# Counting edges per node in a graph layer: two one-hots per 128 edges, or narrow slots by sets of groups

### What does this kernel compute?

```python
row, col = (edge_index[0], edge_index[1])
h = jnp.concatenate([x[row], bcol[row], edge_attr], axis=1)
h = jax.nn.relu(_bn(h @ W1 + b1, g1, be1))
ssum = jax.ops.segment_sum(h, col, num_segments=x.shape[0])
cnt = jax.ops.segment_sum(jnp.ones((h.shape[0],), h.dtype), col, num_segments=x.shape[0])
agg = ssum / jnp.maximum(cnt, 1.0)[:, None]
h2 = jnp.concatenate([x, bcol, agg], axis=1)
h2 = jax.nn.relu(_bn(h2 @ W2 + b2, g2, be2))
return jax.nn.relu(h2 @ W3 + b3)
```

### Which lines change?

The one-hots of every group are dropped. A set is three groups; in a set the four tile columns have a base each, and `dst_f`, less this base, is a slot number from 0 to 31. Each count step, one per fourth group from shortly after the bases are known, compares the slot numbers of two sets with 0 to 31, lets TensorE sum the compared values over the edges into one PSUM column of 128 (4 x 32) slots per set, copies the columns of the step before, and spreads them to the nodes with one pair of one-hots per set of 128 slots. The general branch counts edge by edge in a loop of its own.

```diff
-HOT_SLOTS = 3
+COUNT_SETS = 2
+        COUNT_STEPS = ceil_div(NS, COUNT_SETS)
+        COUNT_FIRST = BACK + 1
+        COUNT_EVERY = min(4, (NG - 4 - COUNT_FIRST) // (COUNT_STEPS + 1))
+        count_at = {COUNT_FIRST + COUNT_EVERY * q: q for q in range(COUNT_STEPS + 1)}
...
-            def one_hot(g):
-                if g >= HOT_SLOTS:
-                    dve.wait_ge(s_cnt, g - HOT_SLOTS + 1)
-                r = rows(g)
-                for k in range(tiles(g)):
-                    j = GT * g + k
-                    dve.tensor_scalar(hot_hi[0:r, g % HOT_SLOTS, k, 0:NH], iota_b[0:r, 0:NH], dst_hi[0:r, j:j + 1], None, ALU.is_equal)
-                    ins = dve.tensor_scalar(hot_lo[0:r, g % HOT_SLOTS, k, :], iota_b[0:r, :], dst_lo[0:r, j:j + 1], None, ALU.is_equal)
-                ins.then_inc(s_hot, 1)
+            def count_rows(q):
+                if q:
+                    u = sets_of(q - 1)
+                    n = len(u)
+                    dve.wait_ge(s_cnt, q)
+                    dve.tensor_copy(slot_cnt[:, 0:n], ps_near[:, 0:n]).then_inc(s_slots, 1)
+                    for i, s in enumerate(u):
+                        dve.tensor_scalar(slot_row[:, i, 0:NH], iota[:, 0:NH], slot_hi[:, s:s + 1], None, ALU.is_equal)
+                if q < COUNT_STEPS:
+                    a, n = sets_of(q)[0] * SG * GT, sum(tiles_of_set(s) for s in sets_of(q))
+                    dve.tensor_tensor(near[:, 0:n, :], dst_f[:, a:a + n].unsqueeze(2).to_broadcast([P, n, SPAN]),
+                                            iota[:, 0:SPAN].unsqueeze(1).to_broadcast([P, n, SPAN]), ALU.is_equal)
+                if q == 0:
+                    ins = dve.memset(ps_near, 0.0)
+                else:
+                    dve.wait_ge(s_slots, q)
+                    dve.memset(ps_near, 0.0)
+                    for i, s in enumerate(u):
+                        ins = dve.tensor_scalar(slot_col[:, i, :], iota[:, :], slot_lo[:, s:s + 1], slot_cnt[:, i:i + 1],
+                                                ALU.is_equal, ALU.mult)
+                ins.then_inc(s_near, 1)
...
-            one_hot(0)
...
-                if g + 1 < NG:
-                    one_hot(g + 1)
                 if g in ranges:
                     ranges[g]()
+                if g in count_at:
+                    count_rows(count_at[g])
...
-            def counts(g):
-                pe.wait_ge(s_hot, g + 1)
-                r = rows(g)
-                for k in range(tiles(g)):
-                    ins = pe.matmul(ps_cnt[0:NH, 0:P], hot_hi[0:r, g % HOT_SLOTS, k, 0:NH], hot_lo[0:r, g % HOT_SLOTS, k, :],
-                                    start=(g == 0 and k == 0), stop=(g == NG - 1), skip_group_check=True)
+            def count_slots(q):
+                pe.wait_ge(s_near, q + 1)
+                if q:
+                    for i, s in enumerate(sets_of(q - 1)):
+                        ins = pe.matmul(ps_cnt[0:NH, 0:P], slot_row[:, i, 0:NH], slot_col[:, i, :],
+                                        start=(s == 0), stop=(s == NS - 1), skip_group_check=True)
+                if q < COUNT_STEPS:
+                    for i, s in enumerate(sets_of(q)):
+                        for g in groups_of(s):
+                            n = i * SG * GT + (g - s * SG) * GT
+                            k, r = GT - tiles(g), rows(g)
+                            ins = pe.matmul(ps_near[k * SPAN:, i:i + 1], near[0:r, n:n + tiles(g), :].rearrange("p t w -> p (t w)"),
+                                            one_b[0:r, 0:1], start=False, stop=(g == groups_of(s)[-1]),
+                                            skip_group_check=True)
                 ins.then_inc(s_cnt, 1)
...
-                if g >= 2:
-                    counts(g - 2)
+                if g - 2 in count_at:
+                    count_slots(count_at[g - 2])
                 if g >= 3:
                     stats(g - 3)
...
-            counts(NG - 2)
             stats(NG - 3)
-            counts(NG - 1)
             stats(NG - 2)
             stats(NG - 1)
```

More of the change, by code:

```diff
@@ L164, in build @@
         at = 3 * EW
[L165 to L168, removed]
+        near = late[:, at:at + COUNT_SETS * EB // 2].bitcast(BF16).rearrange("p (t w) -> p t w", w=SPAN)
+        at += COUNT_SETS * EB // 2
+        slot_row = late[:, at:at + COUNT_SETS * P].rearrange("p (s n) -> p s n", s=COUNT_SETS)
+        at += COUNT_SETS * P
+        slot_col = late[:, at:at + COUNT_SETS * P].rearrange("p (s n) -> p s n", s=COUNT_SETS)
+        at += COUNT_SETS * P
+        slot_hi = late[:, at:at + NS]
+        at += NS
+        slot_lo = late[:, at:at + NS]
+        at += NS
+        slot_hi_i, slot_lo_i = slot_hi.bitcast(I32), slot_lo.bitcast(I32)
+        slot_cnt = late[:, at:at + COUNT_SETS]
+        at += COUNT_SETS + COUNT_SETS % 2
         W1a = late[:, at:at + L]
@@ L178, in build @@
         at += P
-        iota_b = late[:, at:at + P // 2].bitcast(BF16)
-        at += P // 2
         assert at <= late.shape[1] and 3 * EW <= 1024 * M2_SLOTS
@@ L197, in build @@
         assert 1024 + GT * P <= EW
+        fb_hot_hi = late[:, 3 * EW:3 * EW + GE // 2].bitcast(BF16).rearrange("p (k n) -> p k n", k=GT)
+        fb_hot_lo = late[:, 3 * EW + GE // 2:3 * EW + GE].bitcast(BF16).rearrange("p (k n) -> p k n", k=GT)
         totals = mid[:, 0:2 * L]
@@ L210, in build @@
         ones = sb("ones", [P, P])
+        iota_b, one_b = sb("iota_b", [P, P], BF16), sb("one_b", [P, 2], BF16)
         eps = sb("eps", [P, 1])
@@ L260, in build @@
         assert BACK < GF
+        COUNT_STEPS = ceil_div(NS, COUNT_SETS)
+        COUNT_FIRST = BACK + 1
+        COUNT_EVERY = min(4, (NG - 4 - COUNT_FIRST) // (COUNT_STEPS + 1))
+        assert COUNT_EVERY >= 1
+        count_at = {COUNT_FIRST + COUNT_EVERY * q: q for q in range(COUNT_STEPS + 1)}
         rng = sb("rng", [P, 2 * GC])
@@ L283, in build @@
         ps_tot, ps_cnt = psum[:, 4, :], psum[:, 5, :]
+        ps_near = psum[:, 5, 2 * P:2 * P + COUNT_SETS]
         ps_fin = psum[:, 0, 0:4].rearrange("p (h v) -> p h v", h=2)
@@ L320, in build @@
         s_q = sem("s_q")
-        s_hot = sem("s_hot")
+        s_near, s_slots, s_cntmax = sem("s_near"), sem("s_slots"), sem("s_cntmax")
         s_cnt = sem("s_cnt")
@@ L356, in build @@
             sem(n) for n in ("fb_free", "fb_ld", "fb_m", "fb_e", "fb_s", "fb_pe", "fb_add", "fb_wc"))
+        fb_dst, fb_hot, fb_cnt = (sem(n) for n in ("fb_dst", "fb_hot", "fb_cnt"))
         s_n0 = sem("s_n0")
@@ L486, in _ @@
             sp.wait_ge(s_m, NG)
-            sp.wait_ge(s_cnt, NG)
+            sp.wait_ge(s_cnt, COUNT_STEPS + 1)
             sp.wait_ge(s_eam, NG)
@@ L534, in _ @@
             pool.memset(bcol[:, :], 0.0).then_inc(s_const, 1)
-            pool.wait_ge(s_const, 6)
+            pool.memset(one_b[:, :], 1.0).then_inc(s_const, 1)
+            pool.wait_ge(s_const, 7)
             pool.affine_select(out=ident[:, :], in_=ident[:, :], compare_op=ALU.not_equal, fill=1.0, base=0,
@@ L545, in _ @@
                     ).then_inc(s_xg, 16)
-            pool.wait_ge(s_const, 7)
+            pool.wait_ge(s_const, 8)
             for k in range(GT):
@@ L581, in _ @@
             pool.wait_ge(s_m, NG)
-            pool.wait_ge(s_cnt, NG)
+            pool.wait_ge(s_cnt, COUNT_STEPS + 1)
             pool.wait_ge(s_eam, NG)
@@ L612, in _ @@
                     act.dma_start(c[:, :], v.rearrange("(h p) -> p h", p=P)).then_inc(s_wp, 16)
-            act.wait_ge(s_const, 7)
+            act.wait_ge(s_const, 8)
             def chunk_tiles(c):
@@ L703, in _ @@
             windows_free(act)
-            act.wait_ge(s_cnt, NG)
+            act.wait_ge(s_cnt, COUNT_STEPS + 1)
             flag = act.alloc_register("wide_act")
@@ L777, in step @@
                 dve.wait_ge(s_v, steps[0])
-            dve.wait_ge(s_const, 7)
+            dve.wait_ge(s_const, 8)
             def ln_stats(c):
@@ L919, in windows_of_groups @@
                                              ALU.subtract, ALU.subtract)
+                    dve.tensor_scalar(slot_lo[part_k, :], base4[part_k, :, k], slot_no[part_k, 0:1], None, ALU.add)
                 main = dst_f[:, 0:FULL_S * SG * GT].rearrange("p (s i k) -> p s i k", i=SG, k=GT)
@@ L926, in windows_of_groups @@
                 dve.wait_ge(s_flag, 1)
+                step(dve.tensor_copy(slot_hi_i, slot_lo))
+                step(dve.tensor_scalar(slot_lo_i, slot_hi_i, P - 1, None, ALU.bitwise_and))
+                step(dve.tensor_scalar(slot_hi_i, slot_hi_i, P.bit_length() - 1, None, ALU.logical_shift_right))
+                dve.tensor_copy(slot_hi, slot_hi_i)
+                step(dve.tensor_copy(slot_lo, slot_lo_i))
             ranges = {CLEAR: clear_ranges, RANGE: group_destinations, RANGE + 1: group_range, TURN: turned_ranges,
@@ L929, in _, with sets_of @@
                       BACK: windows_of_groups}
-            def one_hot(g):
-                if g >= HOT_SLOTS:
-                    dve.wait_ge(s_cnt, g - HOT_SLOTS + 1)
```

(47 more changed lines are left out.)

### Where does the old version spend its time?

The page is one execution under the profiler, slowest core; times in us unless marked ns, Lnnn a source line. Parts: engine busy times, 40 slices in busy tenths (PEclk is TensorE's granted clock), DMA queues, the critical chain, the costliest instruction groups (busy, mean ns, idle before and its releaser), DMA issues.

```text
span 2851.4 us, 38975 instructions
## 1 busy us (share of the span) xinstructions
PE 2309.5 (81%) x13109; PEld 990.0 (35%) x13109; DVE 1806.8 (63%) x5121; ACT 975.3 (34%) x1601; POOL 1752.2 (61%) x1849
## 2 busy tenths in 40 slices
PE   4677767767887788778877887778769999999989
PEld 3432323322333233323332332233234444434449
DVE  6555555575555555555555555555568898988868
ACT  4422222222222222222222222222235565555646
POOL 7777777777777777777777777777732222222210
PEclk9989999889988898889989899898869999999999
DMA  9677777767777777777777777777669999999956
GB/s 290 213 244 246 244 240 243 258 217 263 247 245 244 240 245 245 244 243 240 245 244 239 246 242 248 240 243 244 230 236 346 344 343 343 337 338 341 339 192 170
DMA packets 270651, 741.15 MB, mean 260 GB/s; under 512 B 46391, under 2 KB 98661, under 8 KB 270448
## 3 DMA queue, kind: packets, MB, share of 16 engines
q1 hardware_dynamic: 189152, 525.28, 51.9%
q0 software_dynamic: 78432, 212.46, 24.8%
q10 hardware_dynamic: 2864, 0.86, 0.1%
HBM read 501.63 MB, written 236.81 MB: 259 GB/s over the span
## 4 chain that ended last, share of the span: by engine, by line
POOL 42%; PE 29%; issue 15%; DMA 10%; DVE 4%; ACT 0%; POOLq 0%; DVEq 0%
POOL sums L567 39%; PE psum L1324 7%; PE psum L1343 6%; DMA sums<-P_d,late 5%; PE psum L1230 5%; DMA late<-m_d 4%; POOL sums L542 3%; PE psum L1184 2%; PE psum L1409 2%; PE psum L1354 2%; DVE sums L973 2%; PE psum L1285 1%; DVE late L1014 1%; PE psum L1197 1%; PE psum L1310 1%
## 5 line engine op out<-in xcount | busy, mean ns | idle before, releaser
L567 POOL DMA_INDIRECT sums<-P_d,late x1581 | 1498.7, 948 | 481.8 <-issue 466.5
L1230 PE MATMUL psum<-late,sums 128*128 128x512 f32 x1660 | 953.8, 701 | 383.1 <-DVE sums L973 371.5
L973 DVE TENSOR_TENSOR sums<-psum,sums 128x1024 f32<-128x1024 f32 x396 | 483.3, 1221 | 896.7 <-DMA sums<-P_d,late 865.8
L655 ACT ACTIVATE sums<-sums 128x1024 f32<-128x1024 f32 x416 | 438.8, 1055 | 1468.8 <-DVE sums L973 1418.8
L1230 PEld LDWEIGHTS psum<-late,sums 128*128 128x128 f32 x1660 | 313.6, 210 | 982.2 <-DVE sums L973 585.5
L1014 DVE TENSOR_TENSOR late<-late,psum 128x1024 f32<-128x1024 f32 x416 | 493.1, 1213 | 42.4 <-DMA late<-m_d 38.3
L1184 PE MATMUL psum<-sums,ones 128*32 128x512 f32 x830 | 463.1, 642 | 0.4 <-ACT sums L655 0.4
L1185 PE MATMUL psum<-sums,ones 128*32 128x512 f32 x830 | 462.9, 641 | 0.0
L1186 PE MATMUL psum<-sums,ones 128*32 128x512 f32 x830 | 462.8, 641 | 0.0
L1187 PE MATMUL psum<-sums,ones 128*32 128x512 f32 x830 | 462.7, 641 | 0.0
L937 DVE TENSOR_SCALAR late<-late 128x128 bf16<-128x128 bf16 x1661 | 444.6, 277 | 0.0
(11 more groups left out here) (189 smaller groups left out, 1913.0 us busy)
## 6 DMA issues: line engine op xcount, KB each, us to landing
m_d<-sums SPq DMA_DIRECT2D x415, 512.0 KB
late<-m_d SPq DMA_DIRECT2D x415, 512.0 KB, 5.5
sums<-in_ea_main SPq DMA_DIRECT2D x103, 512.0 KB
sums<-P_d,late POOLq DMA_INDIRECT x1581
P_d<-sums SPq DMA_DIRECT2D x24, 512.0 KB, 3.2
nodes<-in_x SPq DMA_DIRECT2D x24, 256.0 KB, 6.7
late<-in_x SPq DMA_DIRECT2D x24, 256.0 KB, 3.1
out<-late SPq DMA_DIRECT2D x24, 256.0 KB, 2.5
```

Source lines behind the costliest of these rows:

```text
L567: pool.indirect_dma_start(out=m_s[s][0:r, k * L:(k + 1) * L], out_offset=None, in_=P1_d, in_offset=bass.IndirectOffsetOnAxis(ap=idx[0:r, G ...
L655: act.activation(q_s[g % Q_SLOTS][0:r, 0:w], m_s[g % M_SLOTS][0:r, 0:w], ACT.Square).then_inc(s_q, 1)
L973: dve.tensor_tensor(m_s[s][0:r, 0:w], ps_m[place_m[g]][0:r, 0:w], m_s[s][0:r, 0:w], ALU.add).then_inc(s_m, 1)
L1230: ins = pe.matmul(ps_m[place_m[g]][:, 2 * i * L:2 * (i + 1) * L], ea[:, i * P:(i + 1) * P], W1c[:, :], start=True, stop=g not in xg_no, sk ...
```

### How long did it take before?

| | before |
|---|---|
| median of the runs | 2851.12 us |
| the profiled execution, time | 2853.33 us |
| its span | 2851.4 us |
| busy: TensorE, VectorE, ScalarE, GpSimd | 2309.5, 1806.8, 975.3, 1752.2 us |
| share of GpSimd in the chain that ended last | 42% |
| share of TensorE in it | 29% |
| share of issue, of DMA, of VectorE in it | 15%, 10%, 4% |

### Did it help?

The kernel needs nearly the same time, 0.22% more.

The changed kernel takes 2856.73 us, the median of 38 runs, beside 2848.92 us for the kernel before in 38 runs of its own. The ratio is 1.0022, 95% interval 1.0017 to 1.0028: slower by about 6 us (the two medians lie 7.8 us apart). The profiled execution has a span of 2855.7 us, against 2851.4 us before.

A forecast was written before the change was run, and what follows sets the result against it. GpSimd's back-to-back gathers were taken to bound the first pass; removed and added work off their path summed to 0 for the pass, with 0.5 us allowed at its end: no change, 2850.5 us, range 2845 to 2856.

The forecast's parts named there:

- GpSimd's gathers bound the first pass: First pass: GpSimd issues 1581 row gathers without a hole, 1.25 us each or 1,976 us, over a stretch of 1,979 us.
- a short burst on VectorE costs nothing: Count steps beside the first pass's gathers: seven sum-buffer slots absorb a 3 us burst, so added VectorE work costs 0.
- the removed one-hots cost nothing: First pass: the 3,322 small VectorE compares taken away, about 882 us of overlapping busy time, lie off the gathers' path.
- The way to faster: First pass: VectorE compares lengthen gathers, 60 us between median and minimum, time 2,791 us; faster by over 0.2%, chance 0.10.
- The way to slower: First pass: TensorE's clock falls, slots free late, 12 us at 0.3 us a step, time 2,863 us; slower, chance 0.07.
- The sum: Whole change: total effect on the first pass, put at 0, with 0.5 us allowed at its end.

### Why was the prediction wrong?

The forecast was no change, at 2850.5 us, because no VectorE or TensorE work lies on the gathers' path. Measured were 2856.73 us against 2848.92 us before.

- **That GpSimd's gathers bound the first pass was right.** They run without a hole before (1581 of them in 1,979 us) and after, and idle time between them stayed at 482 us though VectorE's busy time fell by 410 us.
- **The step that failed: a short burst on VectorE costs nothing, since seven slots stand between it and GpSimd.** The slots cover only waits for data. The same section infers that this kind of VectorE operation takes only the read interface, while the making of a DMA's descriptors needs the write interface. These traces show the gather as a whole held, 24 times to over 1.1 us, and not which part of it waited.
- **The sign was in the trace of the kernel before.** Once-only work with two operands in SBUF held a gather there in the same way. The operation ends at 632.09 us and the gather 0.82 us later:

```profile
631.63 0.45 DVE L918 SCALAR_TENSOR_TENSOR off_n<-sums,slot_no 32x139 f32<-32x139 f32 x1
631.73 1.18 POOL L567 DMA_INDIRECT sums<-P_d,late  x1 [0.30 <-issue]
```

- **That the removed one-hots cost nothing was wrong by a little.** The way to faster, short compares that lengthen gathers, was named and priced at 60 us from the gap between median and minimum. It is real but is 3 us: with the one-hots left out the last gather started at 2086.1 us in place of 2089.3 us, and the kernel took 0.9987 of its time. The minimum of 908 ns was the last gather alone, and all others lie above 935 ns; the sign that was there to read was the count of gathers a little above the median, 61 between 0.97 and 1.1 us.
- **The way to slower was the wrong one.** The clock of TensorE was to fall and the slots to come free late. The granted clock of the stretch from 400 to 2080 us went from 0.89 to 0.88, and TensorE's statistics released 44 gathers at 0.3 us each, the usual gap, where they had released 50. With the compare's operand in PSUM, TensorE's load was the same and the slowdown was gone.
- **The sum.** It was put at 0 for the pass and at a gain of 0.5 us at its end. In the traces the last gather starts 10.5 us later, and from there to the second pass's first addition it is 1.7 us less (15.3 for 17.0 us), so the second pass starts 8.8 us later; the medians differ by 7.8 us. The 10.5 us are roughly 11.3 us of holds by the large compare and 1.1 us by the small new ones, less what the removed one-hots had cost. That the measured time lies only some 6 us from the forecast is luck: a loss of 11 us that it didn't have was offset in part by gains that it had put at nothing or nearly so. One thing stays open. The kernel with the compare's operand in PSUM starts its second pass 1.9 us earlier than the kernel before (2104.4 for 2106.3 us) but takes 5 us less (ratio 0.9981); the rest lies in the second pass, whose code is the same, and no run settles it.

### What carries over to other kernels?

When GpSimd issues gathers back to back and sets the pace, a VectorE operation beside them can be on the critical path, however many buffers stand between: look at where its operands lie, not only at its time. Moving one of two SBUF operands to PSUM, here a constant copied there once, took the conflict away, and the compare took the same 0.95 us. Look at the tail of the bound engine's durations (how many of them are long, and what else ran when they started), since median and idle time don't show it.

### What did the runs show of the hardware?

A compare with two operands in SBUF holds a gather if it is running when the gather starts and has 0.13 us or more left. Where the compare starts just ahead of the gather it went either way: held in the changed kernel at 817.50 us, 0.02 us behind the compare's start, and not held at 1789.11 us with the small compares' numbers in PSUM, also 0.02 us behind. Then it is the compare that is longer, 1.01 us in place of 0.95. With the compare made twice in each step, the gather won in this way 8 times, 0.04 us behind the second compare's start, and the compare lasted 1.03 us. The compares that started 0.02 us or more behind a gather's start left it at 0.94 to 0.98 us. VectorE's sum of 1.22 us, with one operand in PSUM and one in SBUF, holds none: in the changed kernel 345 gathers started with 0.13 us or more of it left, and one of them lasted over 1.1 us, which the conversion below held.

Small compares with their row of numbers in SBUF hold gathers too, though their second operand is only one or two columns of scalars: 26 gathers for 1.1 us together in the changed kernel. With the row in PSUM and the scalars still in SBUF they held none.

A conversion from int32 to float32, with one SBUF input, holds a gather even when it starts inside it. In the kernel before (timeline):

```profile
565.09 1.15 DVE L846 CAST sums<-sums 128x1920 f32<-128x1920 int32 x1
```

The gather of 564.56 us lasts 1.79 us and ends at 566.35 us, 0.11 us after the conversion. In six other traces the gather that the conversion starts in also ends 0.12 us after it. In the eighth, with the large compare's numbers in PSUM, a gather started while the conversion ran and ended 0.8 us after it, as with the compares. The Trainium skill, "SBUF — State Buffer", section "A bandwidth-pool intuition that's wrong (but worth ruling out)", says that a DMA issued by GpSimd and held by a VectorE copy is blocked until about 115 ns after the copy's end; the seven traces with the conversion starting inside the gather agree.
